# Spreading half of the edge keys with TensorE in the rows stage of a graph and expert kernel

## The edit

The turns go in pairs. The even turn brings its keys as before. In the odd turn the DMA brings them as one row of 8 KB to one partition; TensorE spreads this row with eight matmuls of 512 columns, whose stationary operand is one row of ones, into PSUM, in four chunks of two banks' width; and ScalarE copies each chunk into `lows[1]` as bf16. To make room in PSUM, the product tile of a turn is now two halves of two banks, each with a sum of its own on VectorE. `lows[0]` takes only even turns.

```diff
--- before.py
+++ after.py
@@ -1022,8 +1022,14 @@
 def rows_stage(nc, K, D):
     T = 4
     TURNS = NQ * P // T
+    PAIRS = TURNS // 2
+    HALF = T * RUN // 2
+    CHUNKS = 4
+    WIDTH = T * PIECE // CHUNKS
     held = []
     def sem(n):
@@ -1034,34 +1040,42 @@
         sb = lambda n, s, d=F32: ctx.enter_context(nc.sbuf_tensor("ro_" + n, s, d))
         pair = lambda n, s, d=F32: [sb(f"{n}{k}", s, d) for k in range(2)]
         lows, hot = pair("lows", [P, T * PIECE], BF16), pair("hot", [P, T * RUN, P], BF16)
-        rows = pair("rows", [P, T, RUN, UROW])
-        ps = [ctx.enter_context(nc.psum_tensor(f"ro_ps{k}", [P, T * RUN, 64], F32)) for k in range(2)]
-        lows_in, stored = [sem(f"lows_in{k}") for k in range(2)], [sem(f"stored{k}") for k in range(2)]
-        hot_ready, product_done, sums_ready, dst_ready, put = [
-            sem(n) for n in ("hot_ready", "product_done", "sums_ready", "dst_ready", "put")]
+        rows, row, ones = pair("rows", [P, T, RUN, UROW]), pair("row", [1, T * PIECE], BF16), sb("ones", [1, P], BF16)
+        ps = [ctx.enter_context(nc.psum_tensor(f"ro_ps{k}", [P, HALF, 64], F32)) for k in range(2)]
+        ps_b = [ctx.enter_context(nc.psum_tensor(f"ro_ps_b{k}", [P, WIDTH], F32)) for k in range(2)]
+        lows_in, row_in = sem("lows_in"), [sem(f"row_in{k}") for k in range(2)]
+        stored = [sem(f"stored{k}") for k in range(2)]
+        ones_ready, hot_ready, product_done, sums_ready, dst_ready, put, spread, copied = [
+            sem(n) for n in ("ones_ready", "hot_ready", "product_done", "sums_ready", "dst_ready", "put", "spread", "copied")]
         block = ctx.enter_context(nc.Block())
-        last = TURNS - 1
-        def turns(body, engine):
+        def pairs(body, engine):
             body(0, 0, 0)
             body(1, 1, 0)
-            with engine.Fori(0, TURNS // 2 - 1) as i:
+            with engine.Fori(0, PAIRS // 2 - 2) as i:
                 body(2 * i + 2, 0, i + 1)
                 body(2 * i + 3, 1, i + 1)
+            body(PAIRS - 2, 0, PAIRS // 2 - 1)
+            body(PAIRS - 1, 1, PAIRS // 2 - 1)
+        more = lambda p: not isinstance(p, int) or p + 1 < PAIRS
         @block.sync
         def _(sp):
-            def bring(it, u):
-                sp.dma_start(lows[u][:, :], D["src_low"][bass.ds(it * T * PIECE, T * PIECE)].partition_broadcast(P)
-                             ).then_inc(lows_in[u], 16)
-            bring(0, 0)
-            bring(1, 1)
-            with sp.Fori(0, TURNS // 2 - 1) as i:
-                for u in range(2):
-                    sp.wait_ge(hot_ready, 2 * i + u + 1)
-                    bring(2 * i + u + 2, u)
+            def bring_row(q):
+                at_least(sp, spread, CHUNKS * (q - 1))
+                at = (2 * q + 1) * T * PIECE
+                sp.dma_start(row[q % 2][:, :], D["src_low"][at:at + T * PIECE].rearrange("(a n) -> a n", a=1)
+                             ).then_inc(row_in[q % 2], 16)
+            bring_row(0)
+            for q in range(PAIRS):
+                at_least(sp, hot_ready, 2 * q - 1)
+                at = 2 * q * T * PIECE
+                sp.dma_start(lows[0][:, :], D["src_low"][at:at + T * PIECE].partition_broadcast(P)).then_inc(lows_in, 16)
+                if q + 1 < PAIRS:
+                    bring_row(q + 1)
         @block.gpsimd
         def _(pool):
@@ -1072,57 +1086,104 @@
         @block.tensor
         def _(pe):
-            def turn(it, u, k):
-                src = blocks_of(nc, mybir.EngineType.PE, K.blocks, it * T, T)
+            def products(it, u, h, src):
                 pe.wait_ge(hot_ready, it + 1)
-                at_least(pe, sums_ready, it - 1)
-                for t in range(T):
-                    for n in range(RUN):
-                        ins = pe.matmul(ps[u][:, t * RUN + n, 0:3 * ROW], hot[u][:, t * RUN + n, :],
-                                        K.parts[:, bass.ds(src[t], 1), :].rearrange("p a c -> p (a c)"), start=True,
+                at_least(pe, sums_ready, 2 * it + h - 1)
+                for n in range(HALF):
+                    ins = pe.matmul(ps[h][:, n, 0:3 * ROW], hot[u][:, h * HALF + n, :],
+                                    K.parts[:, bass.ds(src[(h * HALF + n) // RUN], 1), :].rearrange("p a c -> p (a c)"),
+                                    start=True, stop=True)
+                ins.then_inc(product_done, 1)
+            def spread_row(q, e, k, chunks):
+                if 0 in chunks:
+                    pe.wait_ge(row_in[e], 16 * (k + 1))
+                for c in chunks:
+                    at_least(pe, copied, CHUNKS * q + c - 1)
+                    for m in range(0, WIDTH, 512):
+                        at = c * WIDTH + m
+                        ins = pe.matmul(ps_b[c % 2][:, m:m + 512], ones[:, :], row[e][:, at:at + 512], start=True,
                                         stop=True)
-                ins.then_inc(product_done, 1)
-            turns(turn, pe)
+                    ins.then_inc(spread, 1)
+            def both(p, e, k):
+                src = blocks_of(nc, mybir.EngineType.PE, K.blocks, 2 * p * T, T)
+                products(2 * p, 0, 0, src)
+                products(2 * p, 0, 1, src)
+                if more(p):
+                    spread_row(p + 1, 1 - e, k + e, (0, 1))
+                src = blocks_of(nc, mybir.EngineType.PE, K.blocks, (2 * p + 1) * T, T)
+                products(2 * p + 1, 1, 0, src)
+                if more(p):
+                    spread_row(p + 1, 1 - e, k + e, (2, 3))
+                products(2 * p + 1, 1, 1, src)
+            pe.wait_ge(ones_ready, 1)
+            spread_row(0, 0, 0, range(CHUNKS))
+            pairs(both, pe)
         @block.scalar
         def _(act):
-            def turn(it, u, k):
-                at_least(act, stored[u], 16 * k)
+            def copies(q, chunks):
+                at_least(act, hot_ready, 2 * q)
+                for c in chunks:
+                    act.wait_ge(spread, CHUNKS * q + c + 1)
+                    act.activation(lows[1][:, c * WIDTH:(c + 1) * WIDTH], ps_b[c % 2][:, :], ACT.Copy).then_inc(copied, 1)
+            def store(it, u, p):
+                at_least(act, stored[u], 16 * p)
                 act.activation(rows[u][:, :, :, ROW], K.dst_turned[:, bass.ds(it * T, T), :],
                                ACT.Copy).then_inc(dst_ready, 1)
                 act.wait_ge(dst_ready, it + 1)
-                act.wait_ge(sums_ready, it + 1)
+                act.wait_ge(sums_ready, 2 * (it + 1))
                 act.dma_start(D["rows"][bass.ds(it * T * P, T * P), :].rearrange("(t e) c -> e t c", e=P),
                               rows[u][:, :, :, :].rearrange("e t k c -> e t (k c)")).then_inc(stored[u], 16)
-            turns(turn, act)
+            def both(p, e, k):
+                if more(p):
+                    copies(p + 1, (0, 1))
+                store(2 * p, 0, p)
+                if more(p):
+                    copies(p + 1, (2, 3))
+                store(2 * p + 1, 1, p)
+            copies(0, range(CHUNKS))
+            pairs(both, act)
             for u in range(2):
-                act.wait_ge(stored[u], 16 * TURNS // 2)
+                act.wait_ge(stored[u], 16 * PAIRS)
         @block.vector
         def _(dve):
-            def one_hot(it, u, k):
-                dve.wait_ge(lows_in[u], 16 * (k + 1))
-                at_least(dve, product_done, it - 1)
+            def one_hot(it, u, p):
+                if u == 0:
+                    dve.wait_ge(lows_in, 16 * (p + 1))
+                else:
+                    dve.wait_ge(copied, CHUNKS * (p + 1))
+                at_least(dve, product_done, 2 * (it - 1))
                 dve.tensor_scalar(hot[u][:, :, :].rearrange("p n e -> p (n e)"), lows[u][:, :], K.part, None,
                                   ALU.is_equal).then_inc(hot_ready, 1)
-            def add(it, u, k):
-                dve.wait_ge(product_done, it + 1)
-                at_least(dve, stored[u], 16 * k)
-                dve.tensor_reduce(rows[u][:, :, :, 0:ROW].rearrange("e t k c -> e (t k) c"),
-                                  ps[u][:, :, 0:3 * ROW].rearrange("e n (s c) -> e n c s", s=3), AX.X,
-                                  ALU.add).then_inc(sums_ready, 1)
+            def add(it, u, p):
+                at_least(dve, stored[u], 16 * p)
+                to = rows[u][:, :, :, 0:ROW].rearrange("e t k c -> e (t k) c")
+                for h in range(2):
+                    dve.wait_ge(product_done, 2 * it + h + 1)
+                    dve.tensor_reduce(to[:, h * HALF:(h + 1) * HALF, :],
+                                      ps[h][:, :, 0:3 * ROW].rearrange("e n (s c) -> e n c s", s=3), AX.X,
+                                      ALU.add).then_inc(sums_ready, 1)
+            def both(p, e, k):
+                for u in range(2):
+                    add(2 * p + u, u, p)
+                    if more(p):
+                        one_hot(2 * p + u + 2, u, p + 1)
```

(9 more changed lines are left out.)

## The computation

```python
h = (x_flat @ W_gat).reshape(M, HEADS, NUM_EXPERTS)
a_src = (h * att_src).sum(-1)
e = jax.nn.leaky_relu(a_src[src] + a_dst[dst], negative_slope=0.2)
...
msg = h[src] * alpha[:, :, None]
agg = jax.ops.segment_sum(msg, dst, num_segments=M)
```

## The kernel as it stood

| what | value |
|---|---|
| median of 3 runs | 5887.24 us (5885.97 to 5889.96) |
| profiled execution, its time | 5900.28 us |
| its span | 5898.5 us |
| first sum of the rows stage starts | 1939.9 us |
| last sum of the rows stage starts | 2675.0 us |
| VectorE busy over the span | 73% |
| TensorE matmul busy over the span | 54% |

### One profiled run, no edit

How to read it: one execution, slowest core, us unless ns; L and a number is a source line. 1 busy time by engine, 2 the same in 40 slices (tenths; PEclk the granted TensorE clock), 3 DMA queues, 4 the chain that set the end, 5 groups by cost and what they waited for, 6 DMA issues and landing times. The chain is left out here.

```text
span 5898.5 us, 99645 instructions
## 1 busy us (share of the span) xinstructions
PE 3159.0 (54%) x32292; PEld 2644.0 (45%) x32293; DVE 4302.2 (73%) x7830; ACT 2180.2 (37%) x3842; POOL 1905.4 (32%) x1622
## 2 busy tenths in 40 slices
PE   4633599456520333335777777777743673359500
PEld 3532355333310333335776666776631562258500
DVE  7678799889844677776888888888778647743366
ACT  4654343222200000004666666666644441124200
POOL 3022000000044730004565555555520007720276
PEclk8865699778765555556666676556657885579855
DMA  4000111000012889882111111111217101168622
GB/s 122 0 22 28 64 56 54 18 25 29 18 55 57 267 297 311 301 303 68 40 41 41 40 40 41 40 40 40 39 18 259 54 26 49 51 185 268 178 75 72
DMA packets 353707, 550.30 MB, mean 93 GB/s; under 512 B 53884, under 2 KB 256942, under 8 KB 328382
## 3 DMA queue, kind: packets, MB, share of 16 engines
q1 hardware_dynamic: 167758, 364.19, 18.5%
q0 software_dynamic: 62192, 110.85, 7.7%
q10 hardware_dynamic: 123648, 73.94, 4.1%
HBM read 396.41 MB, written 149.10 MB: 92 GB/s over the span
## 5 line engine op out<-in xcount | busy, mean ns | idle before, releaser
L1204 POOL DMA_INDIRECT su_got<-unit_rows,su_src x768 | 971.4, 1265 | 1240.8 <-ACTq L1265 563.8
L1219 PE MATMUL su_ps_t<-ident_b,su_hot 128*128 128x128 bf16 x6144 | 692.0, 295 | 441.0 <-DVE su_hot L1314 306.0
L1219 PEld LDWEIGHTS su_ps_t<-ident_b,su_hot 128*128 128x128 bf16 x6144 | 590.9, 161 | 515.7 <-issue 316.7
L1271 ACT ACTIVATE su_turned<-su_ps_t 128x1024 bf16<-128x1024 bf16 x768 | 740.6, 1015 | 59.8 <-PE su_ps_t L1219 59.8
L1081 PE MATMUL ro_ps<-parts,ro_hot 128*128 x5120 | 284.5, 235 | 461.3 <-DVE ro_hot L1108 461.3
L1314 DVE TENSOR_TENSOR su_hot<-su_places,su_local 128x2048 bf16<-128x2048 bf16 x384 | 470.3, 1225 | 36.7
L1081 PEld LDWEIGHTS ro_ps<-parts,ro_hot 128*128 128x128 bf16 x5120 | 260.8, 128 | 485.3 <-issue 485.3
L821 POOL DMA_INDIRECT fi_probe<-sorted_keys,fi_chunk_idx x129 | 122.2, 947 | 1074.1 <-DVEq L906 1033.3
L1238 PE MATMUL su_ps_s<-su_parts,su_hot 128*128 128x60 bf16 x6144 | 415.6, 242 | 7.1 <-DVEq L1362 7.1
L1114 DVE TENSOR_REDUCE ro_rows<-ro_ps 128x640 f32<-128x1920 f32 x160 | 344.3, 2152 | 101.2 <-DMA unit_rows<-ro_rows 101.1
L1238 PEld LDWEIGHTS su_ps_s<-su_parts,su_hot 128*128 128x128 bf16 x6144 | 410.5, 166 | 7.3 <-DVEq L1362 7.3
(11 more groups left out here) (422 smaller groups left out, 7152.9 us busy)
## 6 DMA issues: line engine op xcount, KB each, us to landing
ro_lows<-src_low SPq DMA_DIRECT2D x160, 1024.0 KB
unit_rows<-ro_rows ACTq DMA_DIRECT2D x160, 336.0 KB
ce_w<-in_fpack SPq DMA_DIRECT2D x144, 321.0 KB, 4.2
outputs_of_four<-so_result SPq DMA_DIRECT2D x128, 256.0 KB, 2.4
we_rows<-outputs_of_four SPq DMA_DIRECT2D x32, 1024.0 KB, 4.9
ce_x<-expert_rows SPq DMA_DIRECT2D x144, 128.0 KB, 3.5
expert_results<-ce_out ACTq DMA_DIRECT2D x144, 128.0 KB, 3.8
su_got<-unit_rows,su_src POOLq DMA_INDIRECT x768
```

The lines of the kernel that those rows point to most:

```text
L1204: pool.indirect_dma_start(got[u][:, t, :, :].rearrange("e k c -> e (k c)"), None, D["rows"], bass.IndirectOffsetOnAxis(ap=src[u][:, t:t + ...
L1219: ins = pe.transpose(ps_t[t % 2][:, r, :], hot[u][:, :, t * RUN + r], K.ident_b[:, :])
L1271: act.activation(turned[:, t * RUN:(t + 1) * RUN, :], ps_t[t % 2][:, :, :], ACT.Copy).then_inc(t_used, 1)
```

## Expected

DMA bounds the rows stage; afterwards VectorE limits at about 7.2 us a pair, with the single key buffer giving some back: 7.5 us taken, 80 x 7.5 + 10 = 610 us, 130 less, so 5757 us, range 5710 to 5820.

## Measured

The kernel needs nearly the same time, 0.44% less.

| | before | after |
|---|---|---|
| median of five runs | 5885.97 us (5883.79 to 5889.96) | 5861.07 us (5858.6 to 5862.44) |
| ratio, 95% interval | | 0.9956 (0.9942 to 0.9971) |
| profiled execution, its time (span) | 5900.28 us (5898.5) | 5862.44 us (5860.6) |
| first to last sum of the rows stage | 735.1 us | 695.4 us |
| a pair of turns in it | 9.25 us | 8.75 us |

The kernel is 25 us faster by the medians, where 129 us were forecast (5885.97 less 5757). A pair is the time from first to last sum over 159 turns, times two. Between the two profiled executions the stage gave 40 us and the span 38, so little moved outside the stage. That is more than 25 us because the profiled execution of the kernel before took 14 us more than its median: its 9.25 us a pair are some 0.18 us too many if all of it lies in this stage (an estimate, 14 us over 80 pairs).

What follows compares the result with a forecast made beforehand.

Steps and rivals of the forecast that it cites:

- the DMA's throughput held the stage before: Rows stage before the change: DMA bounds it at share 0.92; dropping every second key load cuts DMA work 8.3 to 5.2 us a pair.
- VectorE would be the new limit: Rows stage: VectorE keeps 6.9 us a pair plus some 0.3 for sums in halves, so it limits at about 7.2 us.
- no slack: TensorE in the rows stage: spread 3.6 us plus products 2 x 1.8 us, about 7.2 us a pair if clock stays 0.50.
- The forecast pair of 7.5 us: Rows stage: a pair of turns was put at 7.2 to 8.1 us, and 7.5 us was taken.
- the prediction's own formula: Rows stage time: 80 pairs x 7.5 us + 10 us for the start = 610 us, 130 us less than before.
- the single buffer of loaded keys: Rows stage: next key load must land within 5.6 us but needs 5.7 to 6.8 us, giving back some of the gain.
- TensorE's spread, ScalarE's copies and ScalarE's waits for landed stores might fall in series: Rows stage, strongest way to end slower: a pair takes 9.6 us instead of 9.2, time 5915 us; chance of slower 0.06.
- sums in halves add some 0.3 us a pair: VectorE in the rows stage: splitting sums into halves adds some 0.3 us a pair to its 6.9 us.

## Review

### Why the prediction was wrong

**The main cause of the measured outcome.** The change took the DMA off the stage's limit (share 0.92 to 0.62) but put so much on TensorE, at 1.2 GHz, that little came off: 25 us by the medians, 40 of the stage's 735 us between the profiled executions. With half of the spreading matmuls left out, and all else the same (half of the odd turns' keys are then stale), the kernel took 5706.54 us, ratio 0.9703 against 0.9956. The distance has two parts, each about half. First, TensorE's own limit: with four `rows` buffers in place of two a pair of turns took 7.90 us with TensorE busy for 93%, and with half of the spread 6.95 us with VectorE busy for 98.5%. Second, late stores, 8.75 against 7.90 us. TensorE's spread comes late, so ScalarE's copies of the spread keys end late, and the store that follows them in ScalarE's order is issued 1.25 us after its sums, at nearly the same moment as the next 1 MB key load. Its last packet then ends 5.7 us after the issue, where the other stores need 2.5 us, and the sum that wants the same `rows` buffer two turns later waits. This met 38 of 160 stores, every fourth, and 86.4 of the 86.8 us of waits for stores lie behind these. Four `rows` buffers, and copies of half the keys, each removed the waits alone (5783.94 and 5780.66 us). No run moved the store and left the copies whole, so how much is lateness and how much is the place behind the load is read from the traces and not tested.

**That the DMA's throughput held the stage before: right.** With four `rows` buffers the kernel before stayed at ratio 1.0, with a DMA share of 0.93; its 101 us of waits for stores went, and its waits for key loads grew by 87 us.

**That VectorE would be the new limit, at some 7.2 us a pair: wrong for this kernel.** Its work was sized a little high: 311.4 of 400 us busy at 8.75 us a pair is 6.8 us, and where TensorE had room the pair did fall to 6.95 us. But VectorE did not set the pace.

**That TensorE would have about 7.2 us of work a pair and "no slack": right, and then not priced.** It measured 336.25 of 400 us busy, 7.35 us a pair. The forecast pair of 7.5 us left 0.15 us for everything that TensorE must wait for: PSUM halves that a sum has to free, and its own gaps between groups. These take 0.55 us even with four `rows` buffers (7.90 less 7.35), so by the prediction's own formula the stage with this amount of matmuls comes to 80 x 7.90 + 10 = 642 us, not 610, even without a wait for stores.

**That the single buffer of loaded keys gives some of the gain back, 0.3 us a pair: the step that failed.** It was the only wait that the sum priced (7.5 us less VectorE's 7.2). VectorE's waits in the changed kernel were 0.10 us a pair for loaded keys (7.7 us in the whole stage), 1.09 us for landed stores and 0.79 us for TensorE's products. The stores were counted as DMA work of 1.1 us each and not as a chain: sum, issue, landing, next sum in the same buffer. With the DMA busy for only 62%, a store issued just behind a key load still took 6.6 us from issue to the sum that it released. The Trainium skill's page "DMA: Bandwidth & Descriptors", in "Anatomy of one DMA — SWDGE (gpsimd) path", gives a fixed cost of about 2.0 us and 436 GB/s for a DMA that GpSimd issues; for the 336 KB of a store that makes an estimate of 2.8 us. These stores go out on ScalarE's queue. With copies of half the keys, where no store stood just behind a key load, the median from issue to landing was 2.9 us, close to that estimate.

**That TensorE's spread, ScalarE's copies and ScalarE's waits for landed stores might fall in series, with 6% for a slower kernel: near the mechanism, held to be unlikely.** The spread, the copies and the stores did hang on each other. But the waits were VectorE's, whose sums need the buffer; no wait of ScalarE for a landed store shows in the changed kernel's stage. The pair did not reach the 9.6 us named for this case but came to 8.75 us, 1.25 us over the forecast: 0.40 us of it remains with four `rows` buffers, and 0.85 us is the late stores. 80 x 1.25 = 100 us is nearly the whole miss of 104 us. The measured time, 5861 us, lies above the range's end of 5820 us, since the range held no case in which this chain bites in part.

**That sums in halves add some 0.3 us a pair: too much, and of no weight.** The kernel before with products and sums in halves and nothing else changed took 5891.29 us against 5875.93 us. VectorE's sums in it were busy for 0.13 us a pair more than whole ones.

### What to carry to other kernels

When work moves off a saturated DMA, the next limit is not the engine with the most work alone: add up each engine's work for a pair of turns, and where two come within a few per cent (here 7.35 and 6.8 us), price the waits between them. A buffer's turnaround (compute, issue, landing, reuse) is a chain of its own, and a DMA that is far from full does not make it short. Look at what stands ahead of the issue in the issuing engine's order, and at what transfer is issued just before: here the same 336 KB store needed 5.7 us to its last packet just behind a 1 MB load, and 2.4 us where shorter copies let it go out half a microsecond ahead of that load. A cheap probe for both is to leave out half of the suspect's work and see whether the other wait goes too: here half of the spread also took 83 of 87 us of waits for stores.

### What the runs showed of the hardware

The granted clock of TensorE stayed at 0.50 (1.2 GHz) in every stretch of the rows stage that was looked at, with TensorE busy for 40% before the change, for 84% after it and for 93 to 94% with four `rows` buffers or half of the copies. The sums stage, which follows, had a mean of 0.65 from 2700 to 2800 us, with TensorE busy for 71 of 100 us before the change. The Trainium skill's page "TensorE: Matmul & The Clock Gate", in "What's actually happening", says that the clock goes to 2.4 GHz once TensorE has been kept busy; by that rule one would expect the changed stage at the full clock. The measurement decides: it stayed at 0.50, and no run here tells whether the waits within each pair, the one-row operands or the small products keep it down. Nor does any run show what the spread costs at the higher level.

Four matmuls of 512 columns with one row of operands took 1.88 us, 0.47 us each, at a granted clock of 0.50: the eight of a pair are half of TensorE's work (3.76 of 7.35 us), though each contracts over a single row.

A store on ScalarE's queue that was issued less than 0.1 us behind a 1 MB key load on SyncE's queue had its last packet done 5.4 to 5.9 us after the issue (37 stores of the changed kernel), with the DMA share of the stretch at 0.62. Issued half a microsecond ahead of such a load it took 2.4 us (77 stores, with half of the copies).
